# Mixture weights split by ScalarE and VectorE, and a scan stage written out without loops

### What does this kernel compute?

```python
# stage 0: 16 states n for each feature d
half_dA = 0.5 * delta[..., None] * A
denom_inv = 1.0 / jnp.maximum(1.0 - half_dA, STAB_EPS)
A_bar = (1.0 + half_dA) * denom_inv
Bx = jnp.sqrt(delta)[..., None] * Bp[:, :, None, :] * denom_inv * xn[..., None]
h = a_t * h + bx_t                      # over time
y_t = einsum('bdn,bn->bd', h, c_t)      # then + D_skip * xn
# stages 1 and 3 (5 and 7 with relu, w1, b1, w2, b2)
vals, idx = jax.lax.top_k(logits, K); w = jax.nn.softmax(vals, axis=-1)
h = jax.nn.silu(up) * gate
comb = einsum('bsem,bse->bsm', einsum('bsen,emn->bsem', h, W3), w_full)
```

### Which lines change?

GpSimd splits no weights any more. ScalarE scales and rounds the high half in eighths and VectorE forms the low half of each eighth behind it: the gated weights in stage 1 after the routing, the ReLU weights at the end of stage 3, ahead of the last additions to x. The bias block moves to the start of the phase stage. The scan stage becomes one stream of 64 steps with no loop on any engine; the sum's PSUM bank alternates, and a batch's addition to x comes two steps into the next batch, out of a buffer of its own.

```diff
-        C_BANKS = (2, 3, 5, 6)
+        C_BANKS, Y_BANKS = (2, 3, 5, 6), (4, 7)
...
-            with dve.Fori(0, NB) as b:
-                for n in range(NS + 2):
+            m_o = m_t[:, 0, :]
+            for i in range(NB * NS + 2):
+                if i < NB * NS:
+                    dve.wait_ge(m_bc_ready, i + 1)
+                    if i >= 2:
+                        dve.wait_ge(m_bx_ready, i - 1)
+                    nc.vector.tensor_tensor(m_u[:, i % 2, :], wsq[:, i // NS, :], P[:, i % 2, :], ALU.mult)\
+                      .then_inc(m_u_ready, 1)
...
+                b, late = divmod(i - 4, NS)
+                if b >= 1 and late == 0 or i == NB * NS + 1:
+                    b = b if late else b - 1
+                    dve.wait_ge(m_y_ready, NS * (b + 1))
+                    own.link(nc.vector.scalar_tensor_tensor(out=m_o, in0=y[:, b, :], scalar=col("D_skip"),
+                                                            in1=P[:, Y_BANKS[b % 2], :], op0=ALU.mult, op1=ALU.add))
+                    nc.vector.tensor_tensor(x[:, b, :], x[:, b, :], m_o, ALU.add).then_inc(x_done, 1)
...
+        SPLIT = 8
+
+        def split_weights_act(act, layer, loaded, count, n):
+
+            act.wait_ge(w_loaded[loaded], count)
+            for i in range(SPLIT):
+                part = slice(i * n // SPLIT, (i + 1) * n // SPLIT)
+                nc.scalar.activation(w_h[:, part], raw[:, part], ACT.Copy, scale=W_SCALE).then_inc(w_high_done, 1)
+
+        def split_weights_dve(dve, layer, n):
+
+            for i in range(SPLIT):
+                part = slice(i * n // SPLIT, (i + 1) * n // SPLIT)
+                dve.wait_ge(w_high_done, SPLIT * layer + i + 1)
+                ins = nc.vector.scalar_tensor_tensor(out=w_l[:, part], in0=raw[:, part], scalar=W_SCALE,
+                                                     in1=w_h[:, part], op0=ALU.mult, op1=ALU.subtract)
+            ins.then_inc(raw_split, 1)
...
+            if p == layers[0] and sw:
+                split_weights_act(act, 0, 1, 64, F0_COLS)
...
+            if p == 3 and relu:
+                split_weights_act(act, 1, 5, 64, F1_COLS)
...
+            if p == layers[0] and sw:
+                split_weights_dve(dve, 0, F0_COLS)
...
+            if p == 3 and relu:
+                split_weights_dve(dve, 1, F1_COLS)
...
+            if 5 in early and relu[0] == 5:
+                relu_bias(dve, own)
...
-                if b == 2 and 5 in early and relu[0] == 5:
-                    relu_bias(dve, own)
...
-            if swiglu:
-                pool.wait_ge(w_loaded[1], 64)
-                high_pool(own, raw[:, :], w_h)
...
-            if swiglu:
-                nc.gpsimd.tensor_tensor(w_l, raw[:, :], w_h, ALU.subtract).then_inc(raw_split, 1)
...
-                    split_pool(own, raw[:, 0:F1_COLS], w_h[:, 0:F1_COLS], w_l[:, 0:F1_COLS]).then_inc(raw_split, 1)
```

More of the change, by code:

```diff
@@ L290, in scan_pe @@
             pe.wait_ge(m_u_ready, 1)
[L291 to L308, removed]
+            for i in range(NB * NS + 3):
+                if i < NB * NS:
+                    b, n = divmod(i, NS)
+                    if i >= 2:
+                        pe.wait_ge(m_u_ready, i)
+                    nc.tensor.matmul(P[:, i % 2, :], pick_row[:, n:n + 1].broadcast_to([128, 128]), m_bc[:, b, :],
+                                     start=True, stop=True)
+                    if i >= 4:
+                        pe.wait_ge(m_g_ready, i - 3)
+                    nc.tensor.matmul(P[:, C_BANKS[i % 4], :], pick_row[:, NS + n:NS + n + 1].broadcast_to([128, 128]),
+                                     m_bc[:, b, :], start=True, stop=True).then_inc(m_bc_ready, 1)
+                if i >= 3:
+                    b, n = divmod(i - 3, NS)
+                    pe.wait_ge(m_g_ready, i - 2)
+                    if n == 0 and b >= 2:
+                        pe.wait_ge(x_done, b)
+                    nc.tensor.matmul(P[:, Y_BANKS[b % 2], :], ident[:, :], m_g[:, (i - 3) % 4, :],
+                                     start=n == 0, stop=n == NS - 1).then_inc(m_y_ready, 1)
         def scan_act(act):
@@ L338, in scan_act @@
                     nc.scalar.activation(m_z[:, c - 1, :], m_z[:, c - 1, :], ACT.Exp, scale=0.5).then_inc(m_root_ready, 1)
[L339 to L359, removed]
@@ L361, in scan_pool @@
-        def scan_pool(pool):
[L362 to L369, removed]
+            for i in range(0, NB * NS, 2):
+                b, n = divmod(i, NS)
+                for q in range(2):
+                    nc.scalar.activation(m_l[:, q, :], delta[:, b, :], ACT.Ln, scale=m_half[:, n + q:n + q + 1],
+                                         bias=const(K_ONE)).then_inc(m_sp_ready, 1)
+                for q in range(2):
+                    if i >= 4:
+                        act.wait_ge(m_bx_ready, i + q - 3)
+                    act.wait_ge(m_sp_ready, NB + i + q + 1)
+                    nc.scalar.activation(m_r[:, (i + q) % 4, :], m_l[:, q, :], ACT.Exp, scale=-1.0)\
+                      .then_inc(m_r_ready, 1)
+                for q in range(2):
+                    if i >= 4:
+                        act.wait_ge(m_h_ready, i + q - 3)
+                    act.wait_ge(m_r_ready, i + q + 1)
+                    nc.scalar.activation(m_a[:, (i + q) % 4, :], m_r[:, (i + q) % 4, :], ACT.Copy, scale=2.0, bias=-1.0)\
+                      .then_inc(m_a_ready, 1)
@@ L371, in scan_dve @@
+        def scan_pool(pool):
+            for i in range(NB * NS):
+                pool.wait_ge(m_r_ready, i + 1)
+                pool.wait_ge(m_u_ready, i + 2)
+                if i >= 2:
+                    pool.wait_ge(m_h_ready, i - 1)
+                nc.gpsimd.tensor_tensor(m_bx[:, i % 2, :], m_u[:, i % 2, :], m_r[:, i % 4, :], ALU.mult)\
+                  .then_inc(m_bx_ready, 1)
         def scan_dve(dve, own):
@@ new lines, in scan_dve @@
+            m_o = m_t[:, 0, :]
+            for i in range(NB * NS + 2):
+                if i < NB * NS:
+                    dve.wait_ge(m_bc_ready, i + 1)
+                    if i >= 2:
+                        dve.wait_ge(m_bx_ready, i - 1)
+                    nc.vector.tensor_tensor(m_u[:, i % 2, :], wsq[:, i // NS, :], P[:, i % 2, :], ALU.mult)\
+                      .then_inc(m_u_ready, 1)
+                if 1 <= i <= NB * NS:
+                    m = i - 1
+                    dve.wait_ge(m_bx_ready, m + 1)
+                    dve.wait_ge(m_a_ready, m + 1)
+                    if m >= 2:
+                        dve.wait_ge(m_g_ready, m - 1)
+                    nc.vector.tensor_tensor_scan(out=m_h[:, m % 2, :], data0=m_a[:, m % 4, :], data1=m_bx[:, m % 2, :],
+                                                 initial=0.0, op0=ALU.mult, op1=ALU.add).then_inc(m_h_ready, 1)
+                if i >= 2:
+                    m = i - 2
+                    dve.wait_ge(m_h_ready, m + 1)
+                    if m >= 4:
+                        dve.wait_ge(m_y_ready, m - 3)
+                    nc.vector.tensor_tensor(m_g[:, m % 4, :], m_h[:, m % 2, :], P[:, C_BANKS[m % 4], :], ALU.mult)\
+                      .then_inc(m_g_ready, 1)
+                b, late = divmod(i - 4, NS)
[5 more added lines that the diff above has]
+                    nc.vector.tensor_tensor(x[:, b, :], x[:, b, :], m_o, ALU.add).then_inc(x_done, 1)
@@ L440, in hybrid @@
         raw_split = sem("raw_split")
+        w_high_done = sem("w_high_done")
         e_yh_ready = sem("e_yh_ready")
@@ L2219, in _ @@
             nc.scalar.preload_act_table_set(EXP_LN)
+            if relu and 3 not in phases:
+                split_weights_act(act, bool(swiglu), 5, 64, F1_COLS)
             for p in phases:
@@ L2260, in _ @@
                     causal_pool(pool, own, p)
-                if p == (4 if 4 in phases and relu else relu[0] if relu else None):
-                    pool.wait_ge(x_done, at[p])
-                    pool.wait_ge(w_loaded[5], 64)
-                    split_pool(own, raw[:, 0:F1_COLS], w_h[:, 0:F1_COLS], w_l[:, 0:F1_COLS]).then_inc(raw_split, 1)
                 if p == 4 and 5 in early:
@@ L2284, in _ @@
             own = Own(dve, dve_own)
+            if relu and 3 not in phases:
+                split_weights_dve(dve, bool(swiglu), F1_COLS)
             for p in phases:
```

### Where does the old version spend its time?

How to read it: one execution, slowest core, us unless ns; L and a number is a source line. 1 busy time by engine, 2 the same in 40 slices (tenths; PEclk the granted TensorE clock), 3 DMA queues, 4 the chain that set the end, 5 groups by cost and what they waited for, 6 DMA issues and landing times.

```text
span 1711.2 us, 26460 instructions
## 1 busy us (share of the span) xinstructions
PE 1307.2 (76%) x8624; PEld 651.6 (38%) x8624; DVE 1002.6 (59%) x1920; ACT 879.4 (51%) x1606; POOL 878.5 (51%) x735
## 2 busy tenths in 40 slices
PE   3666651896999999999860986482997999985496
PEld 1112220685222323232230874241784232223385
DVE  5999874573664555646352764554453666655453
ACT  5666630453566565656550552531773355563383
POOL 4777746461476565756615666024581022234474
PEclk8898865897999999999985998795999688986698
DMA  9999911228999900000021221000222011111223
GB/s 251 152 76 171 2 49 47 70 67 151 157 66 171 15 1 1 1 1 1 1 106 59 70 59 51 1 18 33 79 62 56 1 35 32 36 38 38 65 78 101
DMA packets 237533, 105.65 MB, mean 62 GB/s; under 512 B 107618, under 2 KB 229090, under 8 KB 236388
## 3 DMA queue, kind: packets, MB, share of 16 engines
q1 hardware_dynamic: 227428, 83.45, 37.5%
q0 software_dynamic: 9984, 20.60, 3.6%
HBM read 35.79 MB, written 68.21 MB: 61 GB/s over the span
## 4 chain that ended last, share of the span: by engine, by line
PE 59%; DVE 11%; POOL 11%; issue 10%; ACT 4%; DMA 3%; SPq 1%; POOLq 0%; ACTq 0%; DVEq 0%
PE P L483 13%; PE P L1306 7%; POOL s_slots L1089 5%; PE P L1290 5%; POOL WK L368 4%; PE P L1876 3%; PE P L905 3%; PE P L1265 2%; DVE WK L2048 2%; PE P L926 2%; PE P L904 2%; PE P L906 2%; PE P L1836 2%; PE P L1837 2%; PE P L1321 2%
## 5 line engine op out<-in xcount | busy, mean ns | idle before, releaser
L1104 POOL DMA_INDIRECT s_outs<-WK x184 | 215.6, 1172 | 146.7 <-ACT WK L994 109.4
L1442 POOL TENSOR_TENSOR WK<-WK 128x1024 f32<-128x1024 f32 x96 | 226.2, 2356 | 58.3 <-ACT WK L1391 57.9
L1482 DVE TENSOR_REDUCE y<-P 128x2 f16<-128x1024 f32 x128 | 157.6, 1231 | 150.3 <-PE P L1265 150.3
L1089 POOL DMA_INDIRECT s_slots<-WK x128 | 125.8, 983 | 134.1 <-DVE WK L787 97.9
L483 PE MATMUL P<-WK,w_hl 128*128 128x256 f16 (+1 forms) x1380 | 174.0, 281 | 3.4 <-issue 0.9
L1391 ACT ACTIVATE WK<-P 128x512 f32<-128x512 f32 x256 | 139.0, 595 | 50.5 <-PE P L1293 50.5
L368 POOL TENSOR_TENSOR WK<-WK 128x512 f32<-128x512 f32 x64 | 129.7, 2028 | 53.0 <-DVE WK L410 53.0
L483 PEld LDWEIGHTS P<-WK,w_hl 128*128 (+1 forms) x1380 | 133.5, 105 | 29.4 <-issue 12.0
L2022 POOL TENSOR_SCALAR_AFFINE_SELECT WK<-WK 128x256 f32<-128x256 f32 x128 | 51.8, 406 | 178.3 <-ACT WK L1953 177.1
L2048 DVE CUSTOM_DVE_ANT_0 WK<-P,WK 128x128 bf16<-128x128 f32 (+3 forms) x256 | 112.1, 488 | 52.9 <-PE P L1837 52.1
L307 PE MATMUL P<-WK,ident_sb 128*128 128x512 f32 x128 | 81.9, 731 | 76.1 <-DVE WK L426 76.0
(11 more groups left out here) (266 smaller groups left out, 2777.5 us busy)
## 6 DMA issues: line engine op xcount, KB each, us to landing
s_slots<-blank SPq DMA_DIRECT2D x4, 10270.0 KB, 82.4
WK<-s_slots SPq DMA_DIRECT2D x92, 130.0 KB, 2.3
WK<-s_outs SPq DMA_DIRECT2D x32, 256.0 KB, 5.0
c_bounce<-raw SPq DMA_DIRECT2D x16, 256.0 KB, 2.0
s_outs<-WK POOLq DMA_INDIRECT x184
s_slots<-WK POOLq DMA_INDIRECT x128, 2.3
raw<-in_f_up SPq DMA_DIRECT2D x1, 2048.0 KB, 7.6
raw<-in_f_down SPq DMA_DIRECT2D x1, 2048.0 KB, 11.9
```

What stands on the lines that cost most here:

```text
L1089: nc.gpsimd.indirect_dma_start(s_slots[q], bass.IndirectOffsetOnAxis(ap=s_pos[:, t, i:i + 1], axis=0), rows_u[:, t, i, :], None).then_inc( ...
L1104: nc.gpsimd.indirect_dma_start(s_outs, bass.IndirectOffsetOnAxis(ap=blk_u[:, slot, t, TOK_SLOT:TOK_SLOT + 1], axis=0), s_o[:, ring, t, :], ...
L1442: nc.gpsimd.tensor_tensor(a_sum[:, g % 2, :, :], first, a_pt[:, m % PBUF, :, :], ALU.add)\
L1482: nc.vector.tensor_reduce(out=a_nm[:, g % 2, t, 0:65:64], in_=P[:, 0:2, :], op=ALU.max, axis=AX.X, negate=True).then_inc(a_max_done, 1)
```

### How long did it take before?

| what | value |
|---|---|
| median of 3 runs | 1711.67 us (1705.35 to 1713.2) |
| profiled execution | 1712.94 us, its span 1711.2 us |
| busy: PE, VectorE, ScalarE, GpSimd | 76%, 59%, 51%, 51% |
| chain that ended last: PE, VectorE, GpSimd, issue | 59%, 11%, 11%, 10% |
| stage 1: VectorE's last routing operation, first block load | 279.57, 303.47 us |
| stage 3: VectorE idle before its first add to x at 1035.94 | 13.23 us |
| phase stage: VectorE idle before L1664 at 1047.69 | 5.21 us |
| phase stage: L1672, the second time (1076.72) | 0.70 us |
| phase stage: bias block on VectorE (L595 to L606) | 1149.32 to 1154.67 us |
| ScalarE 128x1024 (L1609), VectorE 128x1024 from two operands (L1674, x2) | 1.06 us, 2.48 us |
| DMA busy in the first five slices of 42.8 us | 9 tenths each |

### Faster or slower?

Run time went down by 3.1%.

| | before | after |
|---|---|---|
| median | 1712.43 us (1705.35 to 1721.39, 4 runs) | 1659.46 us (1655.88 to 1661.71, 4 runs) |
| profiled execution | 1712.94 us, span 1711.2 us | 1655.88 us, span 1654.1 us |
| VectorE busy; GpSimd busy | 1002.6; 878.5 us | 977.9; 822.7 us |

The change makes the kernel faster: ratio 0.9686, 95% interval 0.9636 to 0.9736. The medians differ by 53.0 us, the two profiled spans by 57.1 us.

The account below looks back on a forecast made before the run. Where the change acts, VectorE was taken to end the waits, twice held up by GpSimd. Gains of 17 + 16.4 + 5.4 + 17 + 4 - 2 = 58 us gave 1653 us, between 1640 and 1670.

Parts of the forecast that it names:

- The holds: Last scan, scan stage's head, phase stage: VectorE operations held up by GpSimd; freeing them gains 16.4, 5.4 and 17 us.
- The stream: Scan stage's batch ends: one stream removes 22 us of waits but adds two VectorE operations each time; some 17 us remain.
- The bias block: Phase stage: 5.4 us block leaves a batch about 4 us late and fills a 5.2 us idle stretch; 4 us gained.
- The added work: Stages 1 and 3: the split on VectorE is hidden; 2 us taken off for this and slower scatters.
- The stall for instructions: Written-out scan: fetching instructions beside busy DMA stalls 1 us in each of 64 steps, ending near 1718 us; slower 0.02.

### Why was the prediction right?

The main cause of the 53 us is that GpSimd no longer makes long passes over the weights while VectorE works. With the split moved to ScalarE and VectorE, the bias block moved and the scan's loop kept, the kernel took 1674.35 us beside 1713.48 for the kernel before; with the scan written out and GpSimd's passes kept, 1702.37. In the traces the split brings 22 us up to the end of the scan stage, the split and the bias block's move together 19 us in the phase stage, and the stream 17 to 18 us.

- **The holds.** The forecast took the long times of three VectorE operations for waits on GpSimd's passes, worth 16.4, 5.4 and 17 us. This held: 16.4 us at the last scan (17.64 to 1.23 us), 5.3 us at the head (the first scan product moves from 45.49 to 40.21 us), and 16.9 us in the phase stage, whose first addition to x comes 49.97 us after the last of stage 3 instead of 66.85. At the head it was not GpSimd itself that came late: in the kernel before it stood idle for 11.85 us ahead of its first product, waiting for VectorE. What ended the waits was tested: with each pass cut into eight instructions on the same engine the last scan took 3.25 us. The Trainium skill says this in "SBUF — State Buffer", section "SBUF: two separate sides": VectorE and GpSimd share a pair of ports as an exclusive lock, held for a whole instruction, and the other engine blocks. The traces agree: 17.64 us beside one pass of 16.63, 3.25 beside pieces of about 2. By the Trainium skill's "SBUF — State Buffer", section "Who interferes with whom", a VectorE operation with at most one input in SBUF, outside the two-port modes, goes free. The traces agree: four operations that read PSUM took 2.98 us during a pass of GpSimd (the first two lines, before), and 2.98 us in the kernel after without one (the third).

```profile
18.66 7.46 POOL L492 TENSOR_SCALAR raw<-raw 128x8704 f32<-128x8704 f32 x1 [15.05 <-DMA f_router<-in_f_router]
19.84 2.98 DVE L381 TENSOR_SCALAR WK<-P,cols 128x512 f32<-128x512 f32 x4
20.16 2.98 DVE L376 TENSOR_SCALAR WK<-P,cols 128x512 f32<-128x512 f32 x4
```

- **The stream.** The forecast was 22 us of waits at three batch ends, less 1.5 us for the two operations of each, some 17 us. From the first scan product to the last the trace has 17.07 us less, and the boundary step of 3.71 us is 1.4 longer than its neighbours.
- **The bias block.** 4 us were forecast for moving 5.4 us of VectorE's work out of the phase stage's third batch. With the block put back the stage's last two additions to x stood 21.56 us apart instead of 17.75: 3.8 us.
- **The added work.** The split on ScalarE and VectorE was to be hidden but for 2 us. The split itself cost nothing in stage 3, whose first addition still waited 1.39 us for TensorE, and the 32 scatters of stage 1 took 0.95 us longer (39.52 to 40.47 us from first to last).
- **The stall for instructions** of 1 us a step, the forecast's way to be slower, did not come: the written-out scan took 2.33 us a step from 52 to 87 us, the loop's own pace (2.32), with the DMA engines 9 tenths busy in that stretch as before.

The sum was 58 us. By the end of the phase stage the profiled execution after is 60.4 us ahead: 40.2 from the scan stage and 20.7 from the phase stage, less 0.4 from stages 1 to 3. That is 2.4 us more than the sum: 1.3 us came at the end of the scan stage, where VectorE waited 2.12 us for TensorE's last sum instead of 3.38, which no term had, and most of the 2 us for the added work was not needed. Then 3.3 us were lost, so that the spans differ by 57.1. The medians differ by 53.0, and the profiled execution after was the fastest of its four. The loss lies in the causal attention, whose code did not change and which took 3.5 us more in the profiled execution after. In the windows over it, before and then after, the same 1393 products took 236.27 us instead of 231.94 at a granted clock of 0.83 instead of 0.86, a mix of the levels 1.2 and 2.4 GHz (window in us, its length; busy time of PE, weight load, VectorE, ScalarE, GpSimd with their instructions; granted clock; DMA share; GB/s):

```profile
1302.80:1560.30 257.50, 231.94 (x1393) 78.24 (x1391) 161.55 (x589) 136.63 (x191) 61.84 (x142) 0.86 0.10 26
```

```profile
1242.40:1503.40 261.00, 236.27 (x1393) 78.04 (x1391) 161.34 (x589) 136.79 (x191) 61.80 (x142) 0.83 0.10 25
```

Why the clock was lower there was not tried.

### What carries over to other kernels?

A VectorE operation of many times its usual length, ending just after a long GpSimd instruction, was here waiting for that engine, although the profile counts it as busy; look for such pairs before reading busy shares. Move long passes that read SBUF off GpSimd where VectorE has work on the path, to idle stretches of other engines that the chain of waits shows; if they must stay, cut them into short instructions, which bounds each wait but makes both engines wait in turn. A batch loop with a wait for the whole sum at its end costs the fill and drain each time, here 22 us over three boundaries; alternating banks and a late ending took 17 of them back.

### What was not expected of the hardware?

- With GpSimd's passes in eighths VectorE and GpSimd alternated one instruction each, for eight pieces in a row: VectorE's operations of 0.7 us took 2.5 us, and GpSimd's pass grew from 16.00 to 21.73 us. Cutting the passes alone brought 16.8 us at the end of the scan stage and only 7 us in the median.
- Whole runs of one kernel differ by as much as 20 us, and the longer one had the lower granted clock: the kernel before took 1706.13 us at a mean clock of 0.876 and 1726.43 us at 0.859. Terms of 4 us were read from stretches of the trace for that reason, not from whole times.
- The sums that follow a held scan are slower too: the four products of TensorE after it took 3.78 us at the end of the held scan stage, where the granted clock from 216.30 to 240.06 us was 0.50 (the lower level, 1.2 GHz), 2.62 us in the kernel after at a clock of 0.74, and 1.99 us at 1.00 with the split moved and the loop kept. In the held stage the clock had fallen about 1 us before TensorE's 17 us of idle time began (1.00 from 215.00 to 216.40 us, 0.51 from there to 217.38), and it stayed at the lower level through them.
